# Shared experts of all tokens ahead of the routed ones, with the routing steps between their products

**Trace summary.** The page is one execution under the profiler, slowest core; times in us unless marked ns, Lnnn a source line. Parts: engine busy times, 40 slices in busy tenths (PEclk is TensorE's granted clock), DMA queues, the critical chain, the costliest instruction groups (busy, mean ns, idle before and its releaser), DMA issues. The chain is left out here.

```text
span 6297.3 us, 141894 instructions
## 1 busy us (share of the span) xinstructions
PE 4478.9 (71%) x48939; PEld 2131.1 (34%) x49654; DVE 5475.9 (87%) x7466; ACT 4797.7 (76%) x6678; POOL 4600.1 (73%) x3263
## 2 busy tenths in 40 slices
PE   7556666666666666666666666666666657989999
PEld 3322222222222222222222222222222224555555
DVE  8789999999999999999999999999999986542222
ACT  5469999998999888989998999889889983641111
POOL 4568888888888888889888898888888883520000
PEclk9889999999999999999999999999999998979999
DMA  4267777777777777787777777777777770010000
GB/s 129 76 118 142 140 140 146 142 141 140 143 143 142 138 143 140 140 140 143 144 142 155 141 144 142 144 139 140 138 141 142 142 147 22 0 36 7 7 7 7
DMA packets 2231954, 735.83 MB, mean 117 GB/s; under 512 B 2175749, under 2 KB 2209384, under 8 KB 2225545
## 3 DMA queue, kind: packets, MB, share of 16 engines
q1 hardware_dynamic: 2196233, 576.08, 45.1%
q0 software_dynamic: 35456, 157.33, 14.0%
HBM read 168.97 MB, written 27.26 MB: 31 GB/s over the span
## 5 line engine op out<-in xcount | busy, mean ns | idle before, releaser
L911 DVE TENSOR_SCALAR_CACHE_REDUCE scores<-ring,step 128x2048 f32<-128x2048 f32 (+2 forms) x2560 | 4779.7, 1918 | 55.1 <-PE ring L838 43.1
L970 ACT ACTIVATE n_op<-scores,bias 128x2048 uint8<-128x2048 f32 x2048 | 4076.0, 1997 | 283.3 <-DVE m_rest L918 283.2
L786 POOL CAST nT<-pairs 128x2048 f16<-128x2048 uint8 x2048 | 3793.8, 1892 | 518.8 <-DMA pairs<-n_op 503.7
L838 PE MATMUL ring<-x_all,q_op 128*128 128x512 bf16 x7746 | 2147.8, 385 | 704.4 <-DVE scores L911 632.7
L838 PEld LDWEIGHTS ring<-x_all,q_op 128*128 128x128 bf16 x8192 | 682.6, 98 | 1855.2 <-DVE scores L911 1183.1
L835 PE MATMUL ring<-x_all,q_op 128*128 128x512 bf16 x1793 | 571.6, 389 | 772.4 <-DVE scores L911 743.2
L850 PE MATMUL pO<-nT,v_op 128*32 128x128 f16 x32768 | 658.2, 223 | 151.4 <-ACT att_g L988 108.9
L850 PEld LDWEIGHTS pO<-nT,v_op 128*32 128x32 f16 x32768 | 481.2, 98 | 599.8 <-issue 512.8
L835 PEld LDWEIGHTS ring<-x_all,q_op 128*128 128x128 bf16 x2048 | 116.8, 97 | 996.5 <-DVE scores L911 978.9
L970 ACT ACTIVATION_READ_ACCUMULATOR n_op<-scores,bias 128x1 f32 x2048 | 395.2, 193 | 0.0
L1800 DVE TENSOR_TENSOR h_up<-h_gate,pUp 128x512 f32<-128x512 f32 x112 | 76.9, 687 | 299.1 <-ACT h_gate L1789 299.1
(11 more groups left out here) (203 smaller groups left out, 3503.9 us busy)
## 6 DMA issues: line engine op xcount, KB each, us to landing
x_all<-keys_transposed POOLq DMA_DIRECT2D x128, 768.0 KB, 8.5
v_st<-value_integers POOLq DMA_DIRECT2D x128, 256.0 KB, 3.5
pairs<-n_op SPq DMA_TRANSPOSE x2048, 2.7
keys_transposed<-kT_s POOLq DMA_DIRECT2D x32, 384.0 KB, 3.3
cT<-in_ctx_T SPq DMA_DIRECT2D x32, 256.0 KB, 2.7
q_op<-queries_transposed POOLq DMA_DIRECT2D x384, 16.0 KB
x_all<-in_x SPq DMA_DIRECT2D x1, 4096.0 KB, 15.5
value_integers<-v_int SPq DMA_DIRECT2D x1, 4096.0 KB, 13.0
```

The costliest lines, as they stand in the source:

```text
L786: nc.gpsimd.tensor_copy(nT[par][:, j * EK:(j + 1) * EK, :].rearrange("p (a c) b -> p a c b", c=2), src).then_inc(s_un, 1)
L838: mm = nc.tensor.matmul(slot(t, j)[:, n * BANK:(n + 1) * BANK], q_op[b][:, t * P:(t + 1) * P], k_op[b][:, at + n * BANK:at + (n + 1) * BAN ...
L911: nc.vector.tensor_scalar(score[t % 2][:, at:at + width * BANK], slot(t, j)[:, 0:width * BANK], step[b][:, t:t + 1], None, ALU.mult, ALU.m ...
L970: nc.scalar.activation(n_op[par][:, j * EW:(j + 1) * EW], score[par][:, j * EW:(j + 1) * EW], ACT.Exp, bias=bias[par][:], scale=-1.0, accu ...
```

**Starting point.**

- time, median of 3 runs: 6299.75 us (6292.15 to 6300.89)
- profiled execution, own time: 6299.32 us
- its span: 6297.3 us
- mean granted TensorE clock: 0.973
- busy: TensorE, VectorE, ScalarE, GpSimd: 71%, 87%, 76%, 73%

**Reference program.**

```python
xf = hidden_states.reshape(T, D)
scores = jax.nn.sigmoid(xf @ gate_w.T)
topk_w, topk_idx = jax.lax.top_k(scores, TOP_K)
topk_w = topk_w / (topk_w.sum(axis=-1, keepdims=True) + 1e-20)
topk_w = topk_w * SCALE
shared_out = jax.nn.silu(xf @ shared_wg.T) * (xf @ shared_wu.T) @ shared_wd.T
h = jax.nn.silu(jnp.einsum('td,efd->etf', xf, exp_wg)) * jnp.einsum('td,efd->etf', xf, exp_wu)
all_out = jnp.einsum('etf,edf->etd', h, exp_wd)
picked = all_out[topk_idx, jnp.arange(T)[:, None]]
routed_out = (topk_w[..., None] * picked).sum(axis=1)
return (shared_out + routed_out).reshape(B, S, D)
```

**Patch.** Router and experts become one block, and all buffers live at once; the router's PSUM tiles share those of the experts. The 1760 rows are cut so that the shared experts have 3 chunks (128, 128, 96) and the routed ones 11 of 128. First come the shared chunks of all 8 blocks, written out without a loop: they need no weights, so `pWt` and the second multiplication are left out for them, and their down product is added to `x_all` by itself. After each of the first nine shared chunks VectorE does one step of the ranking. The weights are transposed after the shared blocks 4 and 5. Then a loop goes over the 8 blocks, two to an iteration, with 11 routed chunks each, and adds and stores.

```diff
-        NF = -(-F // P)
-        rows = [min(P, F - f * P) for f in range(NF)]
+        FS = SH * (F // NE)
+        SHARED = [(lo, min(P, FS - lo)) for lo in range(0, FS, P)]
+        ROUTED = [(lo, min(P, F - lo)) for lo in range(FS, F, P)]
+        CHUNKS = SHARED + ROUTED
+        NS, NR = len(SHARED), len(ROUTED)
...
+        UP0, DOWN0 = NBLK * NS, QT
...
+        pZ = [pGt[i][:, 0:D].rearrange("p (c n) -> p c n", n=P) for i in range(2)]
+        pR = pDn[0].rearrange("p (t e) -> p t e", e=E)
+        TW = 8
+        NW = QT // TW
+        pW = [pWt[i].bitcast(BF16) for i in range(2)]
...
             @block.tensor
...
+                def up(blk, j, n, i):
+                    lo, r = CHUNKS[j]
+                    pe.wait_ge(s_h, after(n - 2))
+                    for dst, w in ((pGt[i], wg_sb), (pUp[i], wu_sb)):
+                        for c in range(DC):
+                            mm = nc.tensor.matmul(dst[0:r, :], w[:, c, lo:lo + r],
+                                                  zT[:, c, bass.ds(blk * TB, TB), :].rearrange("p t n -> p (t n)"),
+                                                  start=c == 0, stop=c == DC - 1)
+                    if j >= NS:
+                        mm = nc.tensor.matmul(pWt[i][0:r, :], member[:, lo:lo + r],
+                                              wT[:, bass.ds(blk * TB * P, TB * P)], start=True, stop=True)
+                    mm.then_inc(s_up, 1)
+
+                def down(m, t, first, last, n):
+                    pe.wait_ge(s_a, after(m - 2))
+                    for j in range(first, last):
+                        if t == 0 and j >= last - 2:
+                            pe.wait_ge(s_h, after(n + j - first))
+                        lo, r = CHUNKS[j]
+                        mm = nc.tensor.matmul(pDn[t % 2], hidden[0:r, j, t * P:(t + 1) * P],
+                                              wd_sb[0:r, j, :], start=j == first, stop=j == last - 1)
+                    mm.then_inc(s_d, 1)
...
+                pe.wait_ge(s_mw, 6 * 16)
+                for blk in range(NBLK):
+                    for f in range(NS):
+                        n = blk * NS + f
+                        up(blk, f, n, n % 2)
+                    if blk == 0:
+                        pe.wait_ge(s_sc, 1)
+                    for t in range(TB):
+                        down(blk * TB + t, t, 0, NS, blk * NS)
+                    if blk in (4, 5):
+                        turn_weights(2 * (blk - 4))
+                        turn_weights(2 * (blk - 4) + 1)
+                pe.wait_ge(s_wc, NW)
+                pe.wait_ge(s_mc, 1)
+                with pe.Fori(0, NBLK // 2) as k:
+                    for b in range(2):
+                        blk = k * 2 + b
+                        for f in range(NR):
+                            up(blk, NS + f, UP0 + blk * NR + f, (b * NR + f) % 2)
+                        for t in range(TB):
+                            down(DOWN0 + blk * TB + t, t, NS, NS + NR, UP0 + blk * NR)
...
             @block.vector
...
+                def shared(blk, f, n, i):
+                    r = CHUNKS[f][1]
+                    dve.wait_ge(s_si, after(n))
+                    if f == 0:
+                        dve.wait_ge(s_d, after(blk * TB - 1))
+                    nc.vector.tensor_tensor(hidden[0:r, f, :], h_gate[i][0:r, :], pUp[i][0:r, :],
+                                            ALU.mult).then_inc(s_h, 1)
...
+                for blk in range(NBLK):
+                    for f in range(NS):
+                        n = blk * NS + f
+                        shared(blk, f, n, n % 2)
+                        if n < 9:
+                            rank_step(n)
                     for t in range(TB):
...
+                        add(blk * TB + t, t, blk * TB + t)
```

More of the change, by code:

```diff
@@ L1587, in build @@
         SCALE = 2.5
-        assert NF % 2 == 0
+        UP0, DOWN0 = NBLK * NS, QT
+        assert NS == 3 and UP0 % 2 == 0 and all(r == P for _, r in ROUTED)
         mo = ExitStack()
@@ L1591, in build @@
         wu_sb = sb("wu_sb", [P, DC, F], F32, mo)
-        wd_sb = sb("wd_sb", [P, NF, D], F32, mo)
+        wd_sb = sb("wd_sb", [P, NS + NR, D], F32, mo)
         member = sb("member", [PARTS * NE, F], BF16, mo)
@@ L1598, in build @@
         weight = sb("weight", [P, QT, NE], F32, mo)
[L1601 to L1615, removed]
+        z_n = [sb(f"z_n{i}", [P, D], F32, mo) for i in range(2)]
+        before = sb("before", [P, E, E], F32, mo)
+        gt = sb("gt", [P, QT, E, E], F32, mo)
+        eq = sb("eq", [P, QT, E, E], F32, mo)
+        rank = sb("rank", [P, QT, E], F32, mo)
@@ new lines, in build @@
+        chosen = sb("chosen", [P, QT, E], F32, mo)
+        total = sb("total", [P, QT], F32, mo)
+        total_r = sb("total_r", [P, QT], F32, mo)
+        member_f = sb("member_f", [PARTS * NE, F], F32, mo)
+        w_low = sb("w_low", [P, QT, NE], F32, mo)
+        w_parts = sb("w_parts", [P, QT, PARTS, NE], BF16, mo)
+        h_gate = [sb(f"h_gate{i}", [P, TB * P], F32, mo) for i in range(2)]
+        h_up = [sb(f"h_up{i}", [P, TB * P], F32, mo) for i in range(2)]
+        hidden = sb("hidden", [P, NS + NR, TB * P], F32, mo)
@@ new lines, in build @@
+        pGt = [ps(f"pGt{i}", [P, TB * P], F32, mo) for i in range(2)]
+        pUp = [ps(f"pUp{i}", [P, TB * P], F32, mo) for i in range(2)]
+        pWt = [ps(f"pWt{i}", [P, TB * P], F32, mo) for i in range(2)]
+        pDn = [ps(f"pDn{i}", [P, D], F32, mo) for i in range(2)]
+        pZ = [pGt[i][:, 0:D].rearrange("p (c n) -> p c n", n=P) for i in range(2)]
[3 more added lines that the diff above has]
+        pW = [pWt[i].bitcast(BF16) for i in range(2)]
@@ L1616, in build @@
         s_gw = sem("router_weights_loaded", mo)
         s_mw = sem("moe_weights_loaded", mo)
[L1618 to L1626, removed]
+        s_zn = sem("moe_normalised", mo)
@@ new lines, in build @@
+        s_zt = sem("moe_transposed", mo)
+        s_zc = sem("moe_transposed_copied", mo)
+        s_r = sem("router_logits_ready", mo)
+        s_sc = sem("router_scores_ready", mo)
+        s_rt = sem("router_steps", mo)
+        s_bf = sem("order_mask", mo)
+        s_wp = sem("weight_parts_ready", mo)
+        s_wt = sem("weights_transposed", mo)
+        s_wc = sem("weights_transposed_copied", mo)
+        s_mc = sem("member_copied", mo)
+        s_up = sem("up_products_ready", mo)
+        s_si = sem("gate_activated", mo)
@@ L1627, in build @@
+        s_hu = sem("gated_ready", mo)
+        s_h = sem("hidden_ready", mo)
+        s_d = sem("down_product_ready", mo)
+        s_a = sem("experts_added", mo)
+        s_out = sem("output_stored", mo)
         with nc.Block() as block:
@@ L1632, in _ @@
                     sp.dma_start(dst[:], src.rearrange("(c p) n -> p c n", p=P)).then_inc(s_mw, 16)
-                sp.dma_start(member_f[:], a["member"]).then_inc(s_mw, 16)
[L1634 to L1637, removed]
+                sp.dma_start(wd_sb[:, 0:NS - 1, :], a["down"][0:(NS - 1) * P, :].rearrange("(c p) n -> p c n", p=P)
+                             ).then_inc(s_mw, 16)
+                lo, r = SHARED[-1]
+                sp.dma_start(wd_sb[0:r, NS - 1, :], a["down"][lo:lo + r, :]).then_inc(s_mw, 16)
+                sp.dma_start(wd_sb[:, NS:NS + NR, :], a["down"][FS:F, :].rearrange("(c p) n -> p c n", p=P)
+                             ).then_inc(s_mw, 16)
+                sp.dma_start(member_f[:], a["member"]).then_inc(s_mw, 16)
+                with sp.Fori(0, NBLK) as blk:
+                    sp.wait_ge(s_a, after(DOWN0 + TB * (blk + 1) - 1))
+                    sp.dma_start(out_t[:, bass.ds(blk * TB, TB), :], x_all[:, bass.ds(blk * TB, TB), :]
+                                 ).then_inc(s_out, 16)
+                sp.wait_ge(s_out, 16 * NBLK)
             @block.gpsimd
@@ L1648, in _ @@
             def _(pe):
+                for s in (s_up, s_d):
+                    pe.sem_inc(s, START)
                 def turn(t, i):
@@ L1653, in turn, with route, turn_weights @@
                     mm.then_inc(s_zt, 1)
+                def route(t):
+                    pe.wait_ge(s_zc, t + 1)
+                    for c in range(DC):
+                        mm = nc.tensor.matmul(pR[:, t, :], zT[:, c, t, :], gate_sb[:, c, :],
+                                              start=c == 0, stop=c == DC - 1)
+                    return mm
+                def up(blk, j, n, i):
+                    lo, r = CHUNKS[j]
+                    pe.wait_ge(s_h, after(n - 2))
+                    for dst, w in ((pGt[i], wg_sb), (pUp[i], wu_sb)):
+                        for c in range(DC):
+                            mm = nc.tensor.matmul(dst[0:r, :], w[:, c, lo:lo + r],
+                                                  zT[:, c, bass.ds(blk * TB, TB), :].rearrange("p t n -> p (t n)"),
+                                                  start=c == 0, stop=c == DC - 1)
+                    if j >= NS:
[11 more added lines that the diff above has]
```

(172 more changed lines are left out.)

**Outcome.** The edit hardly moved the run time (-0.43%).

| | before | after |
|---|---|---|
| time, median of 22 runs | 6303.3 us | 6278.54 us |
| ratio, 95% interval | | 0.9957 (0.9945 to 0.9968) |
| span of the profiled execution | 6297.3 us | 6271.0 us |

The change makes the kernel about 25 us faster. In the two traces, 24.9 of the 26.3 us between the spans lie between the end of the last router product and the end of the last down product: 661.66 us before, 636.74 after. The other 1.4 us fall ahead of the router's first product, which starts at 5593.26 us before and at 5591.80 after. One of the 22 runs of the changed kernel took 10860 us; it stands in the median and is left out of the ratio.

The account below looks back on a forecast made before the run. TensorE was taken to set the end of the last stage, standing still only ahead of the experts' loop; 19.5 + 11 - 7.4 = 23 us less than 6299.75 gave about 6276 us, range 6266 to 6286.

Parts of the forecast that it names:

- The gap: Between the last router product and the first expert product: of 23.1 us, 3.6 of transposes stay and about 19.5 go.
- The weight product: pWt dropped from 24 shared chunks: about 0.46 us each, 11 us in all.
- The waits of the short blocks: Last down product of each shared block: 0.8 us waiting a block, 6.4 in all, plus 1 us in the first.
- The sum: Whole kernel: 19.5 + 11 - 7.4 = 23 us less than 6299.75, about 6276 us.
- The lower clock: Shared blocks: waits keep TensorE at the lower clock, some 125 us of products take twice as long, about 6400; slower 0.04.
- What stayed hidden: Shared part: the 32 added sums on VectorE stay hidden; no cost was counted for them.

**Why the prediction was right.**

The prediction was 6276 us with a range of 6266 to 6286, 23 us faster; the kernel took 6278.5 us, and the traces differ by 24.9 us in the stage that the change touches. The main cause is that TensorE, which bounds this stage (it is recorded as busy for 638.5 of the 638.6 us of the old experts' loop), no longer stands still for the ranking, and the second is that it does 24 weight products less. With the ranking put ahead of the shared products again, the stage took 15.7 us more; with the weight products put back, 10.6 us more; with both, the time was the old kernel's (ratio 0.9999, 0.9980 to 1.0018).

- **The gap.** Forecast: of 23.1 us without expert products, 3.6 stay as transposes of the weights, and 19.5 go, as the ranking now runs beside the shared products. Measured: all of the gap went, the first shared product following the router at once, and the transposes, now between shared blocks, left two blocks 1.19 and 1.48 us longer. So 23.3 - 2.7 = 20.6 us went. The ranking is most of it but not all: put ahead again, it held TensorE for 16.9 us. The old gap had 2.85 us more between the transposes and the first expert product, in which the weights were copied and the second block began; no run took these two apart. The transposes were sized by their row in the old gap, where the granted clock was 0.50; at a granted clock of 1.00, 16 of them take 1.07 us, where 32 took 3.59.
- **The weight product.** Forecast: a chunk without it takes 3.48 us instead of 3.94, so 0.46 each and 11 us for 24. Measured: 3.43 instead of 3.95, so 0.515 each and 12.4 us. The term came out small because the chunk's passes were sized by those of the down products, 0.218 us for 256 columns, while a shared chunk's take 3.433/16 = 0.215. Put back on the chip, the 24 products cost 10.6 us, 0.44 each, since TensorE's waits for the last chunks' hidden rows shrank by 1.8 us at the same time; that this lies close to the 0.46 is luck. The 0.515 us are more than the product's own pass: its start stands 0.31 us ahead of the next product's, and the passes before and after it take some 0.1 us more each. The Trainium skill, "TensorE: Matmul & The Clock Gate", section "Wait — 56ns, not 53.3ns?", has back-to-back matmuls of 512 columns start 215.7 ns apart at full clock. By that, an estimate, 24 products would be worth 5.2 us; the run with them put back measured twice as much. Here each bf16 product stands alone between f32 ones; whether that is the reason no run tried.
- **The waits of the short blocks.** Forecast: 0.8 us a block and 1 us more in the first, 7.4 us. Measured: the down part of a shared block took 6.06 us, 0.87 more than the 5.19 us that the same passes took without a wait, and 1.19 us more in the first block, where ranking steps of 2.3 us delayed the last multiplication and the sums. That is 7.0 + 1.2 = 8.2 us. With the next block's first products put ahead of the down products, the stage was 7.7 us shorter, nearly all of it.
- **The sum.** 20.6 for the gap + 12.4 for the weight products (24 x 0.515; the 1.8 us lost in waits are in the next term) - 8.2 for the waits = 24.8 us, of the 24.9 us that the traces show. Each of the three terms was forecast about 1 us too small, and the waits, which count against the others, take back one of these.
- **The lower clock.** The strongest way to slower, that the short waits keep TensorE at the lower of its two clocks, did not come: the shared part ran at a mean granted clock of 0.98, and only the first chunk was slow, 5.93 us, about as before (6.59 with its weight product).
- **What stayed hidden.** Of the 32 sums that VectorE adds for the shared experts, TensorE waited for one, 0.66 us in the first block, which is in the 1.2 us above. The split of the loop cost nothing visible: a block of 11 routed chunks took 62.42 us, and 11/14 of the 79.45 us of an old block of 14 is the same.

**What to carry to other kernels.**

Where one engine bounds a stage, a serial chain on another engine just ahead can be won back nearly whole where independent products stand beside it (here 15.7 of the 16.9 us that TensorE stood still for the ranking); look for the part of the work that does not need the chain's result. When a long accumulation is cut in two, look at the last wait of the short piece: its chain of SiLU and multiplication was hidden behind the down passes of thirteen other chunks and is exposed behind those of two, until the next block's first products are put there. And size a product that goes by the difference of the chunks with and without it, then ask whether a wait behind it takes part of the gain.

**What the hardware showed that was not expected.**

A bf16 product between f32 ones takes more from TensorE than its own pass: 0.515 us of the chunk's time, of which 0.31 is its start to the next product's. The passes on either side take the rest: the four before it 1.81 us and the four after it 1.82 us from their start to that of what follows, where four without it take 1.72. Why they are longer was not tried.

Through 37 us of the old kernel's router TensorE is recorded as busy for 36.97, with transposes and products of 8 columns, yet the granted clock stays at 0.50, the 1.2 GHz level. It rises to the 2.4 GHz level only after the experts' first products have begun, in both kernels; in the changed one it is 0.50 from 5629 to 5634 us and 0.92 from 5634 to 5639. The change leaves the router's products as they were, and no run here tried to shorten them.
